# Another order of the score maxima in a language-model block: first unit among the second batch's tower, second unit in bunches among the exponents

### What is the reference?

```python
h = _L0_tok_ref(x, ...)                       # tower: windows, scan, layer norm, 3 x (h + silu(h @ mlp_w))
h = h + _L0_attn_ref(_layernorm(h), ...)      # scores = (qk + pos) / 4; softmax; @ v; @ Wo
h = h + _L0_ffn_ref(_layernorm(h), ...)       # eight experts, weighted by softmax of the mean features' logits
```

### Which lines change?

Only `order()` and its tables change; every step and its instructions stay. The first unit's maxima now start after `tail` step 2 of batch 1, with tail 3 to 8 and setup 0 to 3 of batch 1 among them (`AMONG`), and its `rows` follow at once. Setup 4, 5 and 6 stand after exponent steps 0, 2 and 4. The second unit's maxima start at exponent step 7, two or three to a step (`AHEAD`, which counts all maxima steps that are out by then); from exponent step 15 on there is one to a step, as before.

```diff
-    ("hidden", 1, 1, 2), ("setup", 0, 6), ("tail", 1, 0), ("tail", 1, 1), ("tail", 1, 2), ("tail", 1, 3), ("tail", 1, 4),
-    ("tail", 1, 5), ("tail", 1, 6))
-SLOT = STEPS * UNITS
-BESIDE = {0: (("tail", 1, 7),), 1: (("tail", 1, 8),)} | {2 + k: (("setup", 1, k),) for k in range(7)} | {
-    SLOT - 3: (("norm", 0, 0),), ...
+    ("hidden", 1, 1, 2), ("setup", 0, 6), ("tail", 1, 0), ("tail", 1, 1), ("tail", 1, 2))
+AMONG = {1: (("tail", 1, 3),), 4: (("tail", 1, 4),), 5: (("tail", 1, 5),), 7: (("tail", 1, 6),), 9: (("tail", 1, 7),),
+         11: (("tail", 1, 8),), 12: (("setup", 1, 0),), 13: (("setup", 1, 1),), 14: (("setup", 1, 2),),
+         15: (("setup", 1, 3),)}
+BESIDE = {0: (("setup", 1, 4),), 2: (("setup", 1, 5),), 4: (("setup", 1, 6),),
+          42: (("norm", 0, 0),), ...
+AHEAD = {7: 18, 8: 20, 9: 23, 10: 25, 11: 28, 12: 30, 13: 33, 14: 34}
...
-    for t in range(STEPS * (UNITS + 1) + LAG):
-        if t < STEPS * UNITS:
-            steps.append(("maxima", *divmod(t, STEPS)))
-        e = t - STEPS - LAG
-        if e >= 0:
-            steps.append(("exps", *divmod(e, STEPS)))
...
-        u, k = divmod(t - STEPS, STEPS)
-        if k == LAG - 1 and 0 <= u < UNITS:
-            steps.append(("rows", u))
-        steps += BESIDE.get(t, ())
+    for j in range(STEPS):
+        steps += [("maxima", 0, j), *AMONG.get(j, ())]
+    steps.append(("rows", 0))
+    done = STEPS
+    for e in range(STEPS * UNITS):
+        ahead = AHEAD.get(e, e + STEPS + LAG + 1 if e >= STEPS - 1 else done)
+        for m in range(done, min(ahead, STEPS * UNITS)):
+            steps.append(("maxima", *divmod(m, STEPS)))
+        done = max(done, ahead)
+        if e and e % STEPS == 0:
+            steps.append(("rows", e // STEPS))
+        steps.append(("exps", *divmod(e, STEPS)))
...
+        steps += BESIDE.get(e, ())
```

More of the change, by code:

```diff
@@ L67 @@
     ("windows", 1, 1, 1), ("setup", 0, 3), ("hidden", 1, 1, 0), ("setup", 0, 4), ("hidden", 1, 1, 1), ("setup", 0, 5),
-    ("hidden", 1, 1, 2), ("setup", 0, 6), ("tail", 1, 0), ("tail", 1, 1), ("tail", 1, 2), ("tail", 1, 3), ("tail", 1, 4),
-    ("tail", 1, 5), ("tail", 1, 6))
-SLOT = STEPS * UNITS
-BESIDE = {0: (("tail", 1, 7),), 1: (("tail", 1, 8),)} | {2 + k: (("setup", 1, k),) for k in range(7)} | {
-    SLOT - 3: (("norm", 0, 0),), SLOT - 2: (("norm", 0, 1),), SLOT: (("norm", 0, 2),), SLOT + 14: (("norm", 1, 0),),
-    SLOT + 15: (("norm", 1, 1),), SLOT + 16: (("norm", 1, 2),), SLOT + 17: (("route", 0, 1),), SLOT + 18: (
-    ("route", 0, 2), ("route", 0, 3), ("first", 0), ("relu", 0))}
+    ("hidden", 1, 1, 2), ("setup", 0, 6), ("tail", 1, 0), ("tail", 1, 1), ("tail", 1, 2))
[3 more added lines that the diff above has]
+BESIDE = {0: (("setup", 1, 4),), 2: (("setup", 1, 5),), 4: (("setup", 1, 6),),
+          42: (("norm", 0, 0),), 43: (("norm", 0, 1),), 45: (("norm", 0, 2),), 59: (("norm", 1, 0),),
+          60: (("norm", 1, 1),), 61: (("norm", 1, 2),), 62: (("route", 0, 1),),
+          63: (("route", 0, 2), ("route", 0, 3), ("first", 0), ("relu", 0))}
+AHEAD = {7: 18, 8: 20, 9: 23, 10: 25, 11: 28, 12: 30, 13: 33, 14: 34}
 KEYS = ((0, 5, 1, 6, 2, 7, 3, 4), (4, 0, 5, 1, 6, 2, 7, 3))
@@ L99, in order @@
     steps = list(PROLOGUE)
-    for t in range(STEPS * (UNITS + 1) + LAG):
-        if t < STEPS * UNITS:
-            steps.append(("maxima", *divmod(t, STEPS)))
-        e = t - STEPS - LAG
-        if e >= 0:
-            steps.append(("exps", *divmod(e, STEPS)))
[L106 to L113, removed]
-        u, k = divmod(t - STEPS, STEPS)
-        if k == LAG - 1 and 0 <= u < UNITS:
-            steps.append(("rows", u))
-        steps += BESIDE.get(t, ())
+    for j in range(STEPS):
[10 more added lines that the diff above has]
+        steps.append(("exps", *divmod(e, STEPS)))
+        u, k = divmod(e - 4, STEPS)
+        if u >= 0 and k % 2 == 0:
+            steps.append(("weigh", u, k // 2))
+        u, k = divmod(e - STEPS, STEPS)
+        if u >= 0 and k == 3:
+            steps.append(("kept", u))
+        if u >= 0 and k in FINISH:
+            steps.append(("finish", u, FINISH.index(k)))
+        steps += BESIDE.get(e, ())
     return (*steps, *EPILOGUE)
```

### What did one profiled run look like?

The page is one execution under the profiler, slowest core; times in us unless marked ns, Lnnn a source line. Parts: engine busy times, 40 slices in busy tenths (PEclk is TensorE's granted clock), DMA queues, the critical chain, the costliest instruction groups (busy, mean ns, idle before and its releaser), DMA issues.

```text
span 428.4 us, 4954 instructions
## 1 busy us (share of the span) xinstructions
PE 313.1 (73%) x1741; PEld 159.8 (37%) x1741; DVE 234.9 (55%) x689; ACT 176.9 (41%) x288; POOL 78.6 (18%) x87
## 2 busy tenths in 40 slices
PE   3041737649297248496699999999888879986996
PEld 3030213524144243262133434334343442654564
DVE  3587143894771766869856856866831230253121
ACT  0001423026266004143256665575476644444452
POOL 7777777740000110000120000000000000000000
PEclk9999955669669759588579999999999987998799
DMA  5711111110019993019973000000000000000000
GB/s 137 146 28 28 25 28 26 25 18 0 1 71 207 162 224 50 1 50 245 180 200 51 0 2 2 1 2 2 0 2 1 2 0 0 2 13 2 12 13 14
DMA packets 25497, 21.08 MB, mean 49 GB/s; under 512 B 4840, under 2 KB 21564, under 8 KB 25404
## 3 DMA queue, kind: packets, MB, share of 16 engines
q1 hardware_dynamic: 23424, 18.65, 20.9%
q0 software_dynamic: 2048, 2.10, 2.7%
HBM read 12.36 MB, written 8.39 MB: 48 GB/s over the span
## 4 chain that ended last, share of the span: by engine, by line
PE 56%; DVE 21%; POOL 7%; ACT 7%; issue 6%; DMA 1%; SPq 0%; DVEq 0%; ACTq 0%
PE ps L1201 8%; POOL prob L429 7%; PE ps L1235 7%; PE ps L1177 5%; PE ps L1318 3%; PE ps L1334 3%; PE ps L1343 3%; PE ps L1004 3%; PE ps L1113 3%; PE ps L1216 2%; PE ps L1207 2%; ACT bias L451 2%; PE ps L1095 2%; PE ps L1051 2%; PE ps L1138 2%
## 5 line engine op out<-in xcount | busy, mean ns | idle before, releaser
L451 ACT ACTIVATE prob<-ps 128x512 f32<-128x512 f32 x128 | 72.5, 595 | 43.1 <-PE ps L1201 37.9
L429 POOL DMA_INDIRECT prob<-in_table,idx x64 | 64.0, 1000 | 20.1 <-issue 19.2
L886 DVE TENSOR_REDUCE mx<-ps 128x1 f32<-128x96 f32 (+6 forms) x56 | 36.6, 654 | 31.5 <-PE ps L1177 31.4
L1201 PE MATMUL ps<-qst,kst 102*128 102x512 bf16 (+9 forms) x232 | 49.9, 295 | 1.2 <-ACT prob L451 0.7
L1177 PE MATMUL ps<-kst,qst 96*128 96x512 bf16 x128 | 43.7, 430 | 7.3 <-DVE mx L892 7.3
L888 DVE TENSOR_REDUCE mx<-ps 128x1 f32<-128x864 f32 (+6 forms) x56 | 36.3, 648 | 1.1 <-PE ps L1177 1.1
L1235 PE MATMUL ps<-prob,vt 128*32 128x512 f32 x256 | 35.6, 631 | 0.0
L451 ACT ACTIVATE bias<-ps,fbi,fsc 128x512 f32<-128x512 f32 x24 | 18.5, 777 | 22.5 <-PE ps L1318 21.1
L451 ACT ACT_TABLE_LOAD x9 | 11.5, 1283 | 37.7 <-DVE sc L727 37.6
L440 POOL COPY bias<-pend 64x1024 f32<-64x1024 f32 x4 | 4.2, 1038 | 122.7 <-DMA skewed<-bias 95.6
L1201 PEld LDWEIGHTS ps<-qst,kst 102*128 102x128 bf16 (+2 forms) x232 | 17.5, 99 | 18.3 <-ACT prob L451 10.3
(11 more groups left out here) (217 smaller groups left out, 508.8 us busy)
## 6 DMA issues: line engine op xcount, KB each, us to landing
skewed<-bias SPq DMA_DIRECT2D x4, 1536.0 KB, 11.6
bias<-skewed SPq DMA_DIRECT2D x8, 512.0 KB, 7.8
query_key_parts<-part SPq DMA_DIRECT2D x6, 256.0 KB, 2.0
qst<-query_key_parts SPq DMA_DIRECT2D x12, 128.0 KB, 5.7
kst<-query_key_parts SPq DMA_DIRECT2D x12, 128.0 KB, 6.2
prob<-in_table,idx POOLq DMA_INDIRECT x64, 2.4
w<-in_w SPq DMA_DIRECT2D x1, 576.0 KB, 13.8
bias<-in_x SPq DMA_DIRECT2D x1, 544.0 KB
```

What stands on the lines that cost most here:

```text
L429: pool.indirect_dma_start(emb[:, n, k, :], None, a["table"], bass.IndirectOffsetOnAxis(ap=idx[:, k, n:n + 1].bitcast(U32), axis=0)).then_i ...
L451: nc.scalar.activation(out, in_, func, **kw).then_inc(sem(done), 1)
L886: v.tensor_reduce(mx[:, b, n, h, 0:1], s1024[:, 0:lo], AX.X, ALU.max)
L1201: return mm(o[:, q0 - t0:q1 - t0], kst[0:rows_, b, h, k * P:(k + 1) * P], qst[0:rows_, b, h, q0:q1], start=start, stop=True, skip_group_ch ...
```

### What were the times without the change?

| what | value |
|---|---|
| median of three runs | 433.74 us (432.13 to 434.86) |
| profiled execution | 429.99 us, span 428.4 us |
| TensorE (PE) busy | 313.1 us, 73% |
| VectorE (DVE) busy | 234.9 us, 55% |
| ScalarE (ACT) busy | 176.9 us, 41% |
| mean granted TensorE clock | 0.856 |

### What happened to the run time?

Change in run time: +2.8%.

The changed kernel takes 443.5 us (median of 4 runs, 441.99 to 446.12) against 433.22 us before (median of 4 runs, 432.13 to 434.86): a ratio of 1.0276, 95% interval 1.0219 to 1.0333. It is slower, and the forecast of 431.5 us (425 to 438) was missed. The profiled executions lie further apart (446.12 and 429.99 us) than the medians, so the parts read from the two traces add up to 16 us and not to 10.

The account below looks back on a forecast made before the run. The prediction took VectorE's chain as the limit before the exponents and TensorE as pacing them; 13 - 9 - 1.5 - 3.5 + 3 = 2 us gained, so 431.5 us, range 425 to 438.

Parts of the forecast that it names:

- The first exponent comes 13 us earlier: Ahead of the exponents: the first one starts near 202 instead of 214.81 us, 13 us gained.
- VectorE's gaps: Waits in VectorE's chain before the exponents, 44.13 of 59 us busy in 149 to 208 us; sixteen maxima move in.
- the forecast's strongest way to a slower kernel: Tower steps stall 8 us more behind maxima, clock stays at half into the exponents: about 440 us; slower by over 1%: 0.17.
- TensorE waits 3 to 4 us where the maxima are bunched: Around step 15: eighteen maxima over eight exponent steps make TensorE wait 3 to 4 us, entered as 3.5 us lost.
- What TensorE need not do in steps 0 to 6 comes off those steps: First unit's exponents, TensorE the limit: only three more maxima counted as joining there, 1.5 us lost.
- Setup 4 to 6 cost about 9 us among the exponents: Setup 4 to 6, now among the first exponents where TensorE is the limit, cost about 9 us of its time.
- With setup 2 and 3 close before the rows, the clock gives 3 us back: At the exponents' start: less of the 0.51 clock seen in 210 to 220 us, 3 us gained.
- From step 15 on the orders agree: From exponent step 15 on: same order as before, no gain or loss entered in the sum.

### Why was the prediction wrong?

**The main cause is the bunching of the second unit's maxima, for which 3.5 us had been forecast.** Two or three of them in one exponent step make TensorE, which takes its queue in order and has two pairs of banks for these scores, wait for VectorE's reductions, and the exponents wait behind. With VectorE's reductions of that unit shortened and nothing else touched, exponent steps 7 to 15 fell from 33.97 to 23.51 us, TensorE's direct waits from 5.0 to 0.5 us, and the kernel from 443.5 us (1.0276 of the kernel before) to 436.49 us (1.0081). With setup 4 to 6 put back ahead of the rows, the bunches alone made the difference between 435.72 us (one maxima step to an exponent step, 1.0003 of the kernel before) and 445.94 us (1.0344). The Trainium skill, "Perfetto Trace Analysis", Optimization Strategy, says that the same gap repeating on the engine that should be saturated can mean that there is not enough on-chip buffer for the next tile; this trace agrees, with eight waits of up to 1.0 us on a bank pair.

Point by point:

- *The first exponent comes 13 us earlier.* Right as a number: 200.58 instead of 214.81 us. But the larger part of it had been put down to VectorE's gaps, which the first unit's maxima would fill, and that gave little: from batch 1's first gate activation to the rows the kernel before took 73.93 us, a kernel with the new places of the maxima but setup 4 to 6 still ahead of the rows 71.60 us, and the changed kernel 61.13 us. So of 12.8 us, 10.5 us are setup 4 to 6, put off. Of the forecast's strongest way to a slower kernel, half came true: the tower did not stall further behind the maxima, but the clock did stay at half into the exponents.
- *TensorE waits 3 to 4 us where the maxima are bunched.* This is the term that failed: 7.0 us by the medians and 10.5 us in the two traces (33.97 less 23.51). It had been sized as one balance over eight steps, 26 us of VectorE against 21 us of TensorE (which makes 5 us and not 3 to 4), as if VectorE could work ahead. It can't: it gets two score blocks and no more, stands idle while the exponents' scores run, and is waited for eight times in these steps. The balance itself was sized well, for VectorE's 26.60 us are 3.1 us more than 23.51 us; what was left out are the 7.4 of 33.97 us in which VectorE stood idle. Some 3 us of these come with a second fall of the clock, by an estimate: two kernels with the same order in these steps and a mean granted clock of 0.94, not 0.80, took 30.87 and 30.94 us. A kernel with setup 4 to 6 ahead of the rows and the maxima at the old mean rate, but in groups of three, took 442.99 us (1.0195 of the kernel before), where one to a step took 435.72 us (1.0003); so a burst costs even at a rate that VectorE can follow.
- *What TensorE need not do in steps 0 to 6 comes off those steps* (three more maxima in the stage were counted, at 1.5 us, and not ten more in steps 7 to 15). Wrong. With neither maxima nor setup steps there, steps 0 to 6 took 17.19 us; before the change, with seven maxima, 16.29 us. So taking the maxima out returned nothing, though how much of that is the lower clock (0.60 against 0.73) was not isolated; and ten more of them in steps 7 to 15 had to be paid in full: with VectorE's wait nearly gone those steps still took 23.51 us, 5.6 us over the 17.89 us before.
- *Setup 4 to 6 cost about 9 us among the exponents.* Nearly right: steps 0 to 6 took 28.00 us with them and 17.19 us in the kernel that had them ahead of the rows, 10.8 us. It is also about what their leaving saved ahead of the rows (10.5 us), so in the traces this move by itself is about neither gain nor harm. Most of them ran at half clock: the value matmuls of setup 4 (sixteen records) took 3.51 us, and 1.90 us before.
- *With setup 2 and 3 close before the rows, the clock gives 3 us back.* Wrong sign. Before, TensorE was at 0.50 to 0.52, the lower of its two levels (1.2 of 2.4 GHz), from 199 to 219 us, but until 211 us VectorE's reductions set the pace there (busy 11.66 of 12 us), and only 8 us fell on the exponents. After, 198 to 218 us are at 0.50, all of it among exponents and setup steps, with TensorE busy 18.52 of 20 us. The clock was up just ahead of that (0.99 in 196 to 198 us), but TensorE was busy there only 0.52 of 2 us, waiting at the rows. Unused matmuls in TensorE's wait ahead of setup 2, with the clock at 1.00 in 192 to 200 us, changed nothing: it fell again as the exponents began (0.53 in 201 to 212 us), and the kernel took 442.85 us. A second fall, 243 to 256 us at 0.50, followed a stretch in which the bunches left TensorE 16.96 of 22 us of work; it went away with the shorter reductions. The Trainium skill, "TensorE: Matmul & The Clock Gate", Part 1, calls the slow clock the default that activity releases; both falls, each behind a stretch of waiting, agree with it, but the 20 us at 0.50 with TensorE busy 18.52 us do not. How much the first one costs was not isolated.
- *From step 15 on the orders agree.* Right: from the second unit's rows to the third's 34.84 us, before 34.50 us.

The sum in the two traces: 14.2 us gained ahead of the rows, 11.7 us lost in steps 0 to 6 and 16.1 us in steps 7 to 15 (10.5 us with VectorE's reductions and the second fall of the clock, 5.6 us TensorE's extra maxima), and 2.5 us behind the stage, which no run explains: 16.1 us.

### What carries over to other kernels?

A step moved out of a stretch that waits anyway into one that is already full has to be paid in full there, and what it leaves behind may return nothing: read both stretches before booking a gain. And where a change moves two things, have the trace of each alone: here the earlier start came almost wholly from the one that was paid back later. Where a producer has two buffers and an in-order queue, size a burst step by step, by how long the third one waits for the first to be freed and what stands behind it in the queue, and not as a balance of totals. Work that takes turns with its consumer wants to be spread one by one among the work that doesn't.

### What was not expected of the hardware?

TensorE stayed at half clock for 20 us (198 to 218 us) although it was busy 18.52 us of them; before, in 211 to 219 us, it was busy 7.28 of 8 us at 0.50 until the clock rose. And full clock ahead of a stretch did not carry into it: the changed kernel had 0.99 in 196 to 198 us, and with 24 more matmuls ahead of the rows the clock stood at 1.00 in 192 to 200 us of that run, and the first seven exponent steps still took 27.59 us, against 28.00 us without.
